# Maxima's products of two query tiles on two row halves, and a head's pair moved behind the weighing

## What was changed

The maxima's product of query tile 0 now contracts partitions 0 to 63 and that of tile 1 partitions 64 to 127 instead of both contracting 0 to 79. The minus-maximum rows move from partitions 0 to 7 to 64 to 71. The layout grows from 80 to 128 partitions in six row sets, each with its own copy for keys and for queries (one copy for keys and three for queries before). Each of the two maxima products leaves out some products of the lowest parts, which it had before. Both products of a head wait until both maxima of the head before are taken; before, each waited for its own bank. In the second step of a unit TensorE's order was scores_q, scores_k, weigh, then scores_q of the third step; it is now scores_q, weigh, scores_q of the third step, scores_k. VectorE's normalise moves from the first to the second step.

```diff
@@ -24,6 +24,9 @@
 UNITS = B * GROUPS
 MROWS = 2 * GH
 R = MROWS + ROWS
+TILE_ROWS = 64
+MAX_AT = slice(TILE_ROWS, TILE_ROWS + MROWS)
+ROW_SETS = ((0, 0, SPLIT), (24, 1, SPLIT), (48, 2, 2), (TILE_ROWS + MROWS, 2, 1), (R, 0, SPLIT), (R + 24, 1, SPLIT))
 E, I = 8, 352
 ITILES = [(0, 128), (128, 128), (256, 96)]
 HALF = P // 2
@@ -398,23 +401,24 @@
             def keys_back(b):
 
                 sp.wait_ge(k_wr, 16 * (b + 1))
-                sp.dma_start(k_raw[0:MROWS, b * 4096:(b + 1) * 4096].rearrange("p (u n) -> p u n", u=GROUPS),
+                sp.dma_start(k_raw[MAX_AT, b * 4096:(b + 1) * 4096].rearrange("p (u n) -> p u n", u=GROUPS),
                              sel_d[0:MROWS, :].unsqueeze(1).broadcast_to([MROWS, GROUPS, GH * SK // 2])).then_inc(k_in[b], 16)
-                sp.dma_start(kst[MROWS:R, b * H1 * SK:(b + 1) * H1 * SK],
-                             scrK[b].rearrange("i (d h) n -> (i d) (h n)", h=H1).unsqueeze(1)
-                             .broadcast_to([SPLIT * D1, SPLIT, H1 * SK])).then_inc(k_in[b], 16)
+                for at, i, n in ROW_SETS:
+                    sp.dma_start(kst[at:at + n * D1, b * H1 * SK:(b + 1) * H1 * SK],
+                                 scrK[b, i].rearrange("(d h) n -> d (h n)", h=H1).unsqueeze(1)
+                                 .broadcast_to([D1, n, H1 * SK])).then_inc(k_in[b], 16)
 
             def queries_out(b):
 
-                sp.dma_start(q_raw[0:MROWS, b * 2048:(b + 1) * 2048].rearrange("p (u n) -> p u n", u=2),
+                sp.dma_start(q_raw[MAX_AT, b * 2048:(b + 1) * 2048].rearrange("p (u n) -> p u n", u=2),
                              sel_d[MROWS:2 * MROWS, :].unsqueeze(1).broadcast_to([MROWS, 2, 1024])).then_inc(q_in[b], 16)
                 sp.wait_ge(q_split, b + 1)
                 sp.dma_start(scrQ[b].rearrange("j p n -> p j n"), q_parts).then_inc(q_wr, 16)
                 sp.wait_ge(q_wr, 16 * (b + 1))
-                for i in range(SPLIT):
-                    at = MROWS + i * SPLIT * D1
-                    sp.dma_start(qst[at:at + SPLIT * D1, b * H1 * SQ:(b + 1) * H1 * SQ],
-                                 scrQ[b].rearrange("j (d h) n -> d j (h n)", h=H1)).then_inc(q_in[b], 16)
+                for at, _, n in ROW_SETS:
+                    first = SPLIT - 1 if n == 1 else 0
+                    sp.dma_start(qst[at:at + n * D1, b * H1 * SQ:(b + 1) * H1 * SQ],
+                                 scrQ[b, first:first + n].rearrange("j (d h) n -> d j (h n)", h=H1)).then_inc(q_in[b], 16)
 
             keys_out(0)
             keys_back(0)
@@ -695,8 +699,8 @@
             def minus_max_rows(u):
 
                 arrived(act, f"X{u}")
-                src = half(f"X{u}")[:, 0:P].bitcast(BF16)[0:MROWS, :]
-                dst = qst[0:MROWS, u * GH * SQ:(u + 1) * GH * SQ].rearrange("p (j q) -> p j q", j=GH)
+                src = half(f"X{u}")[:, 0:P].bitcast(BF16)[MAX_AT, :]
+                dst = qst[MAX_AT, u * GH * SQ:(u + 1) * GH * SQ].rearrange("p (j q) -> p j q", j=GH)
                 emptied(a.activation(dst, src.unsqueeze(1).broadcast_to([MROWS, GH, SQ]), ACT.Copy), f"X{u}")
 
             def copy_out(u):
@@ -1050,7 +1054,7 @@
                     if h % GH == GH - 1 and h < GH * UNITS:
                         dve.wait_ge(sq_used, 2 * (h - LEAD + 1))
                         minus_maximum(h // GH)
-                    if j == 0 and u >= 2:
+                    if j == 1 and u >= 2:
                         normalise(u - 2)
                     for kind, b in BESIDE1.get((u, j), []):
                         beside(kind, b)
@@ -1223,13 +1227,14 @@
 
             def score_q(u, j, q, out):
 
-                return m.matmul(out, qst[0:R, (u * GH + j) * SQ + q * P:(u * GH + j) * SQ + (q + 1) * P],
-                                kst[0:R, (u * GH + j) * SK:(u * GH + j + 1) * SK], start=True, stop=True)
+                r = slice(TILE_ROWS * q, TILE_ROWS * (q + 1))
+                return m.matmul(out, qst[r, (u * GH + j) * SQ + q * P:(u * GH + j) * SQ + (q + 1) * P],
+                                kst[r, (u * GH + j) * SK:(u * GH + j + 1) * SK], start=True, stop=True)
 
             def batch_in(b):
 
-                pe.wait_ge(k_in[b], 32)
-                pe.wait_ge(q_in[b], 64)
+                pe.wait_ge(k_in[b], 16 * (1 + len(ROW_SETS)))
+                pe.wait_ge(q_in[b], 16 * (1 + len(ROW_SETS)))
 
             pe.wait_ge(ident_in, 16)
             pe.wait_ge(const_bf, 1)
@@ -1264,9 +1269,8 @@
                 if u % 4 == 0 and j == 0:
                     batch_in(u // 4)
                 for q in range(QT):
-                    n = 2 * (h - LEAD) + q
-                    if n >= 2:
-                        pe.wait_ge(sq_used, n - 1)
+                    if h > LEAD:
+                        pe.wait_ge(sq_used, 2 * (h - LEAD))
                     else:
                         copied(pe, ("K", "V")[q] + str(B - 1))
                     score_q(u, j, q, ps[:, 4 + q, :]).then_inc(sq_ready, 1)
@@ -1318,7 +1322,7 @@
                 pe.wait_ge(negmax1, u + 1)
                 out = half(f"X{u}")[:, 0:P].bitcast(BF16)
                 for q in range(QT):
-                    last = m.transpose(out[0:MROWS, q * P:(q + 1) * P], nm1[:, u % 2, q, :, :].rearrange("p a j -> p (a j)"), identB)
+                    last = m.transpose(out[MAX_AT, q * P:(q + 1) * P], nm1[:, u % 2, q, :, :].rearrange("p a j -> p (a j)"), identB)
                 filled(last, f"X{u}")
 
             def turn_out(u):
@@ -1330,12 +1334,16 @@
             turn_max(0)
             for u in range(UNITS):
                 for j in range(GH):
-                    if GH * u + j + LEAD < GH * UNITS:
-                        scores_q(GH * u + j + LEAD)
+                    h = GH * u + j + LEAD
+                    if h < GH * UNITS and j != 2:
+                        scores_q(h)
+                    if j == 1:
+                        if u >= 1:
+                            weigh(u - 1, 0)
+                            weigh(u - 1, 1)
+                        if h + 1 < GH * UNITS:
+                            scores_q(h + 1)
                     scores_k(u, j)
-                    if j == 1 and u >= 1:
-                        weigh(u - 1, 0)
-                        weigh(u - 1, 1)
                     if j == 2 and u + 1 < UNITS:
                         turn_max(u + 1)
                     if j == 3 and u >= 1:
```

## The computation

```python
x = x + xattn0(layernorm(x), ctx)            # 2 heads of 64
x = x + ffn0(layernorm(x))
# second attention:
qh, kh, vh = heads(q @ wQ.T + wQ_b), heads(ctx @ wK.T + wK_b), heads(ctx @ wV.T + wV_b)
scores = einsum('bhsd,bhtd->bhst', qh, kh) / sqrt(8)
scores = where(mask == 0, -1e9, scores)
x = x + (softmax(scores) @ vh) @ wO.T + wO_b
x = x + experts(layernorm(x))                # one of 8 experts per token
```

## The kernel as it stood

| what | value |
|---|---|
| median of 3 runs (lowest, highest) | 298.31 us (297.84, 299.78) |
| the profiled execution: its time, its span | 297.84 us, 296.0 us |
| TensorE matmuls, busy | 260.0 us (88%) |
| VectorE busy | 186.7 us (63%) |
| ScalarE busy | 143.7 us (49%) |
| PE share of the chain that ended last | 45% |
| granted TensorE clock, 95 to 105 us | 0.50 |
| granted TensorE clock, 110 to 230 us | 1.00 |

### One profiled run, no edit

One profiled execution on the slowest core, in us unless ns is written; L12 is line 12 of the kernel. 1 busy time (PEld: TensorE's weight loads), 2 busy tenths in 40 slices (PEclk: granted clock), 3 DMA queues, 4 the chain that ended last, 5 costly groups with the idle time before them and its releaser, 6 DMA issues.

```text
span 296.0 us, 5874 instructions
## 1 busy us (share of the span) xinstructions
PE 260.0 (88%) x2048; PEld 134.1 (45%) x2048; DVE 186.7 (63%) x659; ACT 143.7 (49%) x273; POOL 92.1 (31%) x108
## 2 busy tenths in 40 slices
PE   0899998697698999999999999999999888969991
PEld 0345656365353334444443434434444445545550
DVE  3280965859868645787788786767876236724440
ACT  1267475433044455575646656656666533424440
POOL 2642593604403300000330020300214542567633
PEclk9999999989697589999999999999999999979998
DMA  6990356241565409940000699922102792369500
GB/s 178 409 418 16 110 125 166 66 126 42 117 152 133 135 1 317 297 122 24 2 0 2 160 393 379 308 77 79 38 0 57 265 384 86 76 195 375 181 20 7
DMA packets 20812, 44.69 MB, mean 151 GB/s; under 512 B 1670, under 2 KB 15757, under 8 KB 19824
## 3 DMA queue, kind: packets, MB, share of 16 engines
q1 hardware_dynamic: 9296, 30.63, 32.0%
q10 hardware_dynamic: 9824, 10.00, 11.7%
q0 software_dynamic: 1664, 3.69, 3.6%
HBM read 30.90 MB, written 13.93 MB: 151 GB/s over the span
## 4 chain that ended last, share of the span: by engine, by line
PE 45%; DVE 9%; ACT 8%; issue 4%; DMA 3%; POOL 1%; POOLq 0%; DVEq 0%
PE banks L1310 11%; PE banks L1296 8%; PE banks L1226 6%; DVE scores_unused L977 6%; PE banks L1291 5%; PE banks L1375 5%; ACT p_region L716 4%; ACT q_region L700 3%; PE banks L1091 2%; PE banks L1402 2%; PE banks L1097 1%; DMA binned_dram<-token_rows,mask_bias 1%; DMA q_region<-binned_dram,mask_bias 1%; PE banks L1391 1%; PE banks L1382 1%
## 5 line engine op out<-in xcount | busy, mean ns | idle before, releaser
L977 DVE CUSTOM_DVE_ANT_0 scores_unused<-banks,mask_bias 128x512 bf16<-128x512 f32 x128 | 82.9, 687 | 26.0 <-PE banks L1226 25.2
L716 ACT ACTIVATE p_region<-banks 128x1024 f32<-128x1024 f32 x64 | 65.1, 1020 | 45.8 <-PE banks L1296 45.8
L487 POOL TENSOR_TENSOR ln_rstd<-ln_var_eps,minus_half 128x2 f32<-128x2 f32 x16 | 12.2, 764 | 122.0 <-DVE ln_var_eps L785 122.0
L1226 PE MATMUL banks<-k_region,q_region 80*128 80x512 bf16 x128 | 43.9, 404 | 3.2 <-DVE max L977 2.1
L1296 PE MATMUL banks<-q_region,k_region 80*128 80x256 bf16 x256 | 40.7, 284 | 0.0
L1310 PE MATMUL banks<-p_region,values 128*9 128x256 f32 x512 | 32.3, 395 | 0.0
L1296 PEld LDWEIGHTS banks<-q_region,k_region 80*128 80x128 bf16 x256 | 20.3, 99 | 17.0 <-issue 15.2
L1291 PE MATMUL banks<-mask_bias_by_key,ident_bf 64*64 64x512 bf16 x256 | 26.9, 411 | 0.6 <-ACT q_region L700 0.6
L1375 PE MATMUL banks<-k_region,q_region 128*64 x64 | 22.1, 468 | 1.5 <-ACT q_region L747 0.8
L569 POOL DMA_INDIRECT binned_dram<-token_rows,mask_bias x8 | 8.2, 1023 | 45.7 <-issue 45.7
L1376 PE MATMUL banks<-k_region,q_region 128*64 128x352 f32 x64 | 22.1, 468 | 0.0
(11 more groups left out here) (146 smaller groups left out, 441.9 us busy)
## 6 DMA issues: line engine op xcount, KB each, us to landing
binned_dram<-ctx_region ACTq DMA_DIRECT2D x2, 4626.0 KB, 24.6
k_region<-experts_dram SPq DMA_DIRECT2D x17, 544.0 KB, 5.0
k_region<-k_parts_dram SPq DMA_DIRECT2D x4, 1152.0 KB
k_region<-experts_dram SPq DMA_DIRECT2D x1, 3808.0 KB, 19.7
q_region<-q_parts_dram SPq DMA_DIRECT2D x12, 192.0 KB
k_region<-mask1k_dram SPq DMA_DIRECT2D x1, 2048.0 KB, 12.5
k_region<-mask_dram SPq DMA_DIRECT2D x1, 2048.0 KB, 16.8
k_parts_dram<-q_region SPq DMA_DIRECT2D x4, 384.0 KB, 2.8
```

The lines of the kernel that those rows point to most:

```text
L716: a.activation(pt[:, u % 2, j, :, :].rearrange("p (c t) q -> p c (t q)", c=2), ps[:, c:c + 2, :], ACT.Exp, scale=float(D1) ** -0.5).then_i ...
L977: return v.tensor_tensor_reduce(out=junk[:, q, :], in0=scores, in1=m1b[:, QT * (u // 4) + q, :], scale=1.0, scalar=-3e38, op0=ALU.add, op1 ...
L1226: return m.matmul(out, qst[0:R, (u * GH + j) * SQ + q * P:(u * GH + j) * SQ + (q + 1) * P], kst[0:R, (u * GH + j) * SK:(u * GH + j + 1) * ...
```

## A guess before measuring

The bound was a chain through TensorE, ScalarE and the maxima, once per four heads: +0.1 us against the lightest period, but roughly 0.35 us saved on average, -3 to -4 us over 14 periods; predicted 295.0 us, range 290 to 300.5.

## On the chip

The kernel now needs 6.6% more time.

The changed kernel takes 316.32 us (median of 12 runs, 312.12 to 320.67); the kernel before, run beside it, 297.75 us. The ratio is 1.066, 95% interval 1.057 to 1.075: slower by 6.6%. The profiled execution took 315.39 us with a span of 313.6 us, against 297.84 and 296.0. Ratios here compare undisturbed runs only, for the kernel before often the two quickest of a set, so they can differ by some two per cent from the quotient of two medians.

A forecast was written before the change was run, and what follows sets the result against it.

The forecast's parts named there:

- The added copies: Ahead of the second attention: the added copies of rows come early enough; the first batch may lose up to 1 us.
- The rival named for a slower time: Second attention: ScalarE, 3.3 us in series, sets the pace; two query-copy issues delay first maxima; near 302 us; slower chance 0.16.
- Two maxima products on row halves: Second attention, TensorE: two 512-column products, 0.45 us one after the other, should take about half side by side.
- two such pairs: Second attention's chain: two pairs of maxima products lie on it, saving about 0.4 us per period.
- The moved order: Second attention: second head's key products go behind the weighing, -0.9 +1.4 us; with the pairs' -0.4, +0.1 against the lightest period.
- side work: TensorE, second attention: about 1 us slack behind second and third heads swallows much of it, roughly 0.35 us per period.
- The series of exponential, copy, exponential and maxima rows on ScalarE: Behind the weighing: second head's exponential (1.02 us) and copy (0.38 us) run before third's exponential; ScalarE 3.3 us in series.

## Afterwards

### Why the prediction was wrong

The main cause: the copies of the new layout cost 15.5 of the 18.6 us. With the layout and its copies alone, computing as before, the kernel took 313.2 us against 297.6. They move 120 rows of keys per batch in place of 72, at 133 GB/s in place of 179, and the small write of the query parts to DRAM is issued behind them. The copies that wait for this write were issued 12.1 us after it in place of 2.1, and TensorE stood still for 11.4 us before the first maxima product. That this write waits for the keys ahead of it was shown by issuing the second batch's keys after the first batch's queries: what waits for the first write then came 2.1 us behind it and what waits for the second batch's write 24.3 us, with a new stall of 4.4 us in the loop.

The rest is in the loop. A period is the time from one weighing to the next. Seven of the fifteen periods (the second to the sixth, the ninth and the tenth) ran at a granted clock of 1.00 in all of these traces:

| kernel | mean of the seven periods | span of the profiled execution | its mean granted clock |
|---|---|---|---|
| before | 9.26 us | 296.0 us | 0.950 |
| layout and copies alone | 9.40 us | 312.3 us | 0.928 |
| and row halves, each product waiting for its own bank | 9.34 us | 307.3 us | 0.945 |
| and the joint wait | 9.48 us | 311.0 us | 0.922 |
| and the order: the changed kernel | 9.69 us | 313.6 us | 0.927 |
| before, with the order alone | 9.44 us | 299.9 us | 0.948 |

Point by point:

- The added copies were said to come early enough, with a loss of up to 1 us in the first batch. This is the step that failed. It counted issues on SyncE and left out the bytes in flight ahead of a small write on which everything waits. The first maxima product came 11.3 us late and the first weighing 6.6 us; counted from each kernel's first write of key parts, which came 1.6 us earlier in the changed kernel, it is 12.9 and 8.2 us. The rival named for a slower time (two additional issues of query copies delay the first maxima, and ScalarE in series sets the pace: 302 us) had both places right. Its first mechanism was wrong: there are three additional query copies and five additional key copies per batch, and 10.0 us of the delay are the wait of the write, not the time to issue copies. From the first query copy to the first product it was 2.7 us more.
- Two maxima products on row halves were said to take half, and two such pairs to lie on the chain, -0.4 us a period. The first is nearly right: 0.39 us a pair against 0.60 at the same clock. The second is not. With row halves added to the copies and each product waiting for its own bank, the period fell by only 0.06 us: one of the two pairs, the last ahead of the weighing, is made one product at a time as VectorE frees the banks. The median fell by 3.7 us (309.5 against 313.2), which looks close to the forecast, but of the 5.0 us between the two traces 2.5 lie behind the sixteenth weighing, where no maxima product is left and the granted clock was 0.96 against 0.91.
- The joint wait was not priced at all. In the kernel before, the first product of a head was made while VectorE took the second maximum; now both wait for both. It cost 2.9 us in medians (312.4 against 309.5) and 0.14 us a period at a clock of 1.00, more than running side by side had brought there.
- The moved order was said to cost 0.1 us a period and to buy slack that swallows 0.35 us of side work. Wrong in sign: the order alone on the kernel before cost 3.5 us (301.2 against 297.7), 0.18 us a period at a clock of 1.00. The series of exponential, copy, exponential and maxima rows on ScalarE was foreseen, 3.3 us of it. As the chain reads, TensorE's slack lies where it waits for ScalarE, and side work put there shortens nothing, while behind the weighing the exponentials start later: ScalarE's idle time before them grew from 45.8 to 69.2 us with the order alone.
- The sum of the steps in medians, +15.5 - 3.7 + 2.9 + 3.9, is the 18.6 us by construction, since each kernel adds one part to the one before it; the last step, 3.9 us, compares medians of different sets of runs. The kernel before alone, with a mean granted clock between 0.985 and 0.942, ranged from 289.8 to 299.0 us, so the three small steps are less sure than the first.

What stays open: of the copies' 15.5 us the trace puts 9.4 ahead of the first weighing and 6.9 behind it, in a span 16.3 us longer. Of the later part about 3 us go with a granted clock of 0.77 in a stretch that had 1.00 before. In the changed kernel 15 periods at +0.43 us are 6.5 of the 10.2 us that the loop lost; the rest lies in periods with a clock of 0.84 and 0.90 that had 1.00 before. No run shows why the clock fell there, nor whether the stalls have to do with it. Of the part ahead, fewer key copies with 16 rows outermost in place of 8 gave back 3.1 us; bytes, number of copies and rows outermost were not told apart further.

### What to carry to other kernels

Before enlarging a layout that is filled by copies, look for the small transfer that stands behind them in the same queue and that an engine waits for: price the bytes ahead of it, not the issues. Making one engine's work shorter brings only what its consumer lets through: a pair that runs side by side must find both of its outputs free at once, and asking for that gave up the overlap with the consumer and more than ate the gain here. When an operation is moved behind a long one, follow the engine that consumes it: what matters is how many of its operations then stand in series, not the slack on the engine that moved. And before a difference of a few us between two kernels is put down to an edit, compare their stretches at the same granted clock.

### What the hardware showed unexpectedly

All 16 DMA engines busy (share 1.00) moved 161 GB/s of broadcast key rows, 8 engines (0.51) moved 133 and 12 (0.75) 179: more engines did not bring a proportional rate for this pattern. The windows hold only 61 to 88 packets, and the copies differ in their number and destination rows too.

The kernel before ranged from 289.79 to 299.01 us within one set of seven runs, with mean granted clocks from 0.985 down to 0.942: a spread of 3% with the same instructions.

The Trainium skill, "Part 3: Packing small matmuls — row/col tiling" in "TensorE: Matmul & The Clock Gate", says that matmuls in different row groups of the array run concurrently. The trace of the kernel with row halves and own waits agrees: a pair of 64-row products of 512 columns took 0.39 us, the same as one such product alone.
